# A two-layer graph network with experts on one core: edge bucketing laced into the first tile loop, a mask moved to ScalarE, one-plane position look-up, other scatter shares

## The chip, the cores and the metric

One core of a Trainium2 chip. The metric is the device time of one execution, in microseconds, as the median of the runs.

## The reference, cut to what matters

```python
# x: (3125, 256) float32; src, dst: (50000,), sorted by dst; edge_type_8, edge_weight: (50000,)
x = x + gnn0(layernorm(x), [src, dst], ...)  # x @ W, softmax over heads, gathered rows
x = x + ffn0(layernorm(x), edge_index0, ...) # h = x @ W_gat; segment softmax over 32768 edges
                                             # of their own + loops; scores -> top 2 of 4 experts
transformed = einsum('ni,rio->rno', layernorm(x), W_rel)          # 8 relations
msg = transformed[edge_type, src] * edge_weight[:, None]
x = x + relu(segment_sum(msg, dst, 3125))
x = x + ffn1(layernorm(x), ...)              # top 2 of 8 experts, MLP 256 -> 1024 -> 256
```

## The kernel before, in words

Nodes lie in 25 blocks of 128 (`NB = 25`; `NT = 26` tiles with padding), one node to a lane. The stages run in this order.

1. The first graph layer ("val"). The SyncE queue loads X, then three weight arrays (`attn_in`), then the four edge arrays of 50000 (`CC = 392` columns on 127 partitions plus a rest of 216, lines 412 to 414), then small parameters. VectorE forms two weight columns (lines 1399 to 1402), takes the statistics of 26 tiles, and normalizes tile after tile (line 1371). TensorE turns a tile (lines 952, 953) and multiplies it (line 969), ScalarE copies it out and stores it to `tab_val`, with two buffers.
2. The bucketing of the 50000 edges by destination block (`bucket_places`, `bucket_counts`). After the last tile of val, VectorE writes a one-hot row of the edges for each of 25 blocks (line 1178). TensorE sums them in 28 matmuls (line 921) for the totals, from which VectorE takes where each block starts (to line 1189). Then, block after block, TensorE makes two count matmuls of 392 columns (lines 934, 935), VectorE scans one (line 1196) and adds the other (line 1200). Line 1217 masks the 25 rows with the one-hots, line 1219 sums them, and each edge has its record's place.
3. GpSimd gathers 25 blocks of val rows; VectorE mixes them in five groups (`mix`), and ScalarE, TensorE and VectorE make the expert scores.
4. `edge_places`: a counting sort of the other 32768 edges, 256 columns (`CB`) in 32 groups of 8. VectorE writes one-hots of the lane (`lanes_of`, line 1245). In the main loop TensorE turns them (line 888), ScalarE copies them (`turned`, line 742), TensorE compares the edges of a column with each other (line 896), and VectorE multiplies the result by the strictly triangular matrix `before` (`masked`, line 1292). TensorE looks the position up in a high and a low part (`look_up`, lines 879, 880), 50 columns for each edge column; VectorE picks and sums them (`placed`, lines 1299, 1302). `place` (lines 1319, 1321), `place_values` on ScalarE (line 749) and line 904 on TensorE put the source ids in order. Of the 38 iterations, 6 to 31 have every part.
5. Expert layer 0 on TensorE (lines 1042, 1054), the segment scans of its edges, relation products (line 962), 416 gathers and sums (lines 608, 1082), expert layer 1.

GpSimd's queue is one list: the gathers of stage 3, then 392 scatters of the 50000 edge records (`scatter`, line 574), cut into four shares c1 to c4. Behind c1 (128) stand 25 scatters of segment starts, behind c2 (112) the 256 gathers of stage 4's sorted sources (line 590), behind c3 (56) 25 gathers of sums, and c4 (96) stands last. The main VectorE work behind expert layer 0 waits for the 256 gathers. SyncE loads the sorted records (line 484) at tile 23 of 26 of the relation products, once all of c4 has landed.

Of the kernel before, what the change touches and what calls it, by code (L numbers as in the profile page):

```python
# [14 lines left out]
P = 128  # L15
# [17 lines left out]
def graph_layers(nc, x, src, dst, etype, eweight, w_gat, attn_l, attn_r, w_score, att_src, att_dst, b_gat, ln_gamma,  # L33
# [41 lines left out]
    with ExitStack() as ctx:  # L75
# [55 lines left out]
        pad_rec = sb("pad_rec", [P, 32, ROW])  # L131
        adm5 = sb("adm5", [P, NT, SH + 1])
# [86 lines left out]
        chosen_pre = part(SAME + 8 * P, 8, 2 * NB)  # L219
        LANES = SAME + 8 * P + 16 * NB  # L220
# [132 lines left out]
        STAGES = [("val", BIG_TILES * 2, 32, NB), ("c1", 16, 16, 128), ("start", 16, 16, NB), ("c2", 16, 16, 112), ("src", 16, 16, CB),  # L353
                  ("c3", 16, 16, 56), ("sum", 16, 16, NB), ("c4", 16, 16, CC - 296), ("rel", 16, 16, TC)]
# [35 lines left out]
        def _(sp):  # L390
            sp.wait_ge(s("filled"), 1)
            sp.dma_start(X[:, 0:FULL, :], x[0:FULL * P, :].rearrange("(t p) d -> p t d", p=P)).then_inc(s("x_in"), 16)
# [17 lines left out]
            full, rest = EC // CC, EC % CC  # L410
            ohv, cnt, pk, di, si, ti, addr, wi = parts
            for o, i in ((di, dst), (si, src), (ti, etype), (wi, eweight)):
                sp.dma_start(o[0:full, :], i[0:full * CC].rearrange("(p c) -> p c", c=CC)).then_inc(s("edges_in_c"), 16)
                sp.dma_start(o[full:full + 1, 0:rest], i[full * CC:EC].rearrange("(o c) -> o c", o=1)).then_inc(s("edges_in_c"), 16)
# [226 lines left out]
        def _(act):  # L641
# [102 lines left out]
            def place_values(x):  # L744
# [112 lines left out]
        def _(pe):  # L857
            pe.wait_ge(s("consts"), 1)
            def edge_places():
# [11 lines left out]
                def look_up(g):  # L871
# [5 lines left out]
                    for q in range(8):  # L877
                        o = ps[4 + g % 2]
                        pe.matmul(o[:, q * 2 * NB:(q + 1) * 2 * NB], hot_turn[g % 2][:, q, :], pre_parts[:, g * 8 + q, :], start=True, stop=False)
                        mm = pe.matmul(o[:, (q * 2 + 1) * NB:(q + 1) * 2 * NB], same[g % 2][:, q, :], hot_blk[:, g * 8 + q, :], start=False, stop=True)  # L880
# [10 lines left out]
                def compare(g):  # L891
                    for half in range(2):
                        pe.wait_ge(s("turn_kept"), g * 2 + half + 1)
                        for q in range(4):
                            h = hot_turn[g % 2][:, half * 4 + q, :]
                            mm = pe.matmul(ps[2 + half][:, q * P:(q + 1) * P], h, h, start=True, stop=True)
# [19 lines left out]
            def bucket_counts():  # L916
# [11 lines left out]
                def counts(n, u, first):  # L928
                    if u == 3 and first:
                        pe.wait_ge(s("totals_read"), 1)  # L930
                    if not first:
                        pe.wait_ge(s("placed"), n - 3)
                    o = ohv[:, bass.ds(n, 1), :].rearrange("p a c -> p (a c)")
                    pe.matmul(ps[u][:, 0:CC], ones_b[:], o, start=True, stop=True)
                    pe.matmul(ps[4 + u][:, 0:CC], upto[:], o, start=True, stop=True).then_inc(s("block_sums"), 1)
                for u in range(4):
                    counts(u, u, True)
                with pe.Fori(1, NB // 4) as i:
                    for u in range(4):
                        counts(i * 4 + u, u, False)  # L940
# [929 lines left out]
```

## Time and profile before

| | |
|---|---|
| median of 3 runs | 2401.79 us (2400.41 to 2402.71) |
| the profiled execution | 2397.6 us, span 2395.7 us |
| busy: TensorE, VectorE, ScalarE, GpSimd | 73%, 49%, 21%, 55% of the span |

The shares are means over stages that differ: VectorE is nearly always busy from 120 us to 580 us and hardly at all from 1900 us on, where TensorE is busy all the time. Each stage is to be read by itself. A time such as "450.16" is microseconds from the start of the span.

### The profile page before, as it was taken

The numbers are of one execution on the slowest core, as the hardware profiler recorded it, in microseconds if no ns is written. First come the engines' busy times: TensorE is split into PE (matmuls) and PEld (weight loads), VectorE is DVE, ScalarE is ACT, GpSimd is POOL, SyncE is SP. The second block draws the span as 40 slices with busy tenths as digits, with TensorE's granted clock in tenths as the row PEclk, the third lists the DMA queues.
The fourth block names the chain that finished last, engine by engine and source line by source line (L and its number), as shares of the span: only waits on it lengthen the run. The fifth ranks groups of instructions, "written<-read, shape, count | busy, mean of one in ns | idle before, by whom it ended". The sixth has DMA issues, their size and how long they took to land.

```text
span 2395.7 us, 27572 instructions
## 1 busy us (share of the span) xinstructions
PE 1757.2 (73%) x7112; PEld 1176.2 (49%) x7112; DVE 1165.1 (49%) x2333; ACT 498.0 (21%) x1128; POOL 1325.1 (55%) x1312
## 2 busy tenths in 40 slices
PE   2722315556999999007998899888986299999996
PEld 2302314443687877003443343333335188888886
DVE  3397799998411111825554666666655711111110
ACT  1202434555222221001220000000001032333222
POOL 0116787777777777567504777777770033333332
PEclk9755556665999999558997655655565599999998
DMA  3401000001122221055634333333335256676664
GB/s 99 106 11 35 7 1 3 3 3 49 30 59 52 59 53 48 21 161 165 219 145 134 105 105 105 105 105 105 105 102 131 81 162 189 189 201 191 200 188 132
DMA packets 200588, 237.45 MB, mean 99 GB/s; under 512 B 65189, under 2 KB 161130, under 8 KB 200202
## 3 DMA queue, kind: packets, MB, share of 16 engines
q1 hardware_dynamic: 123722, 141.22, 18.5%
q0 software_dynamic: 56592, 78.82, 14.8%
q10 hardware_dynamic: 20208, 16.62, 2.2%
q8 instruction: 29, 0.48, 0.1%
q14 instruction: 37, 0.30, 0.0%
HBM read 167.19 MB, written 68.25 MB: 98 GB/s over the span
## 4 chain that ended last, share of the span: by engine, by line
PE 46%; DVE 24%; POOL 13%; issue 8%; DMA 6%; ACT 1%; DVEq 0%; SPq 0%; ACTq 0%; POOLq 0%
POOL arena L608 12%; PE psum L1116 9%; PE psum L1128 9%; PE psum L1054 7%; PE psum L962 7%; PE psum L1042 6%; DMA arena<-tab_rel,arena 3%; DVE pay L1321 3%; DVE got L1245 3%; PE psum L1082 2%; DVE arena L1292 2%; DVE arena L1480 2%; PE psum L969 1%; DMA tab_val<-rows 1%; DVE pay L1319 1%
## 5 line engine op out<-in xcount | busy, mean ns | idle before, releaser
L608 POOL DMA_INDIRECT arena<-tab_rel,arena x416 | 393.2, 945 | 225.2 <-issue 108.1
L1082 PE MATMUL psum<-arena,hot 128*128 128x256 f32 x832 | 456.6, 658 | 74.8 <-DMA arena<-tab_rel,arena 51.6
L574 POOL DMA_INDIRECT rec_c<-arena x392 | 421.4, 1075 | 119.5 <-issue 119.5
L1082 PEld LDWEIGHTS psum<-arena,hot 128*128 128x128 f32 x832 | 196.4, 292 | 335.2 <-DVE hot L1526 151.5
L590 POOL DMA_INDIRECT pay<-tab_src,src_sorted x256 | 243.3, 951 | 78.0 <-issue 78.0
L1526 DVE TENSOR_SCALAR hot<-psum,arena 128x128 f32<-128x128 f32 x416 | 170.2, 410 | 183.8 <-PE psum L1082 175.0
L630 POOL DMA_INDIRECT acc_out<-arena,slot_ids x64 | 101.9, 1592 | 283.2 <-DVE arena L1840 184.2
L1116 PE MATMUL psum<-arena 128*128 128x256 f32 x1024 | 228.8, 382 | 0.8 <-ACT arena L836 0.8
L1128 PE MATMUL psum<-arena 128*128 128x256 f32 x1024 | 226.3, 379 | 0.0
L1837 DVE TENSOR_TENSOR arena<-psum,arena 128x256 f32<-128x256 f32 x64 | 27.2, 424 | 376.7 <-PE psum L1128 376.7
L1116 PEld LDWEIGHTS psum<-arena 128*128 128x128 f32 x1024 | 196.3, 192 | 28.2 <-ACT arena L836 1.2
L1128 PEld LDWEIGHTS psum<-arena 128*128 128x128 f32 x1024 | 192.2, 190 | 24.8
L1547 DVE TENSOR_TENSOR arena<-arena,psum 128x256 f32 x416 | 171.7, 413 | 32.5 <-issue 26.3
L844 ACT ACTIVATE arena<-psum,arena 128x256 f32<-128x256 f32 x256 | 121.1, 473 | 308.3 <-PE psum L1116 308.2
L962 PE MATMUL psum<-arena,xTs 128*128 128x512 f32 x416 | 184.0, 596 | 0.0
L1520 DVE TENSOR_TENSOR arena<-psum,b 128x256 f32<-128x256 f32 x100 | 42.4, 424 | 287.2 <-PE psum L1054 287.2
L1042 PE MATMUL psum<-arena 128*128 (+1 forms) x640 | 178.3, 438 | 0.6 <-DVEq L1505 0.6
L1054 PE MATMUL psum<-arena 128*128 128x256 f32 x800 | 176.1, 379 | 0.8 <-DVE arena L1520 0.7
L1054 PEld LDWEIGHTS psum<-arena 128*128 128x128 f32 x800 | 151.9, 190 | 24.1 <-issue 1.1
L1042 PEld LDWEIGHTS psum<-arena 128*128 128x128 f32 x640 | 123.2, 193 | 50.4 <-issue 2.6
L620 POOL DMA_INDIRECT arena<-tab_tok,slot_ids x64 | 63.7, 996 | 129.8 <-DVEq L1823 110.2
L776 ACT ACTIVATE arena<-psum,b 128x320 f32<-128x320 f32 x160 | 84.1, 527 | 243.8 <-PE psum L1042 243.8
(349 smaller groups left out, 1966.4 us busy)
## 6 DMA issues: line engine op xcount, KB each, us to landing
arena<-in_L_ffn_W SPq DMA_DIRECT2D x64, 1024.0 KB, 5.5
tab_rel<-arena SPq DMA_DIRECT2D x104, 256.0 KB, 2.1
tab_y<-arena ACTq DMA_DIRECT2D x20, 640.0 KB, 3.4
arena<-tab_y SPq DMA_DIRECT2D x20, 640.0 KB, 9.0
arena<-tab_rel,arena POOLq DMA_INDIRECT x416, 2.7
rec_c<-arena POOLq DMA_INDIRECT x392, 2.1
arena<-in_L_ffn_W SPq DMA_DIRECT2D x8, 512.0 KB, 5.4
pay<-tab_src,src_sorted POOLq DMA_INDIRECT x256, 2.4
```

The costliest lines, as they stand in the source:

```text
L574: pool.indirect_dma_start(rec_c, bass.IndirectOffsetOnAxis(ap=pk[:, c, 3:4].bitcast(I32), axis=0), pk[:, c, :], None).then_inc(slot, 16)
L590: pool.indirect_dma_start(pay[:, c, :], None, tab_src, bass.IndirectOffsetOnAxis(ap=src_sorted[:, c:c + 1], axis=0)).then_inc(slot, 16)
L608: pool.indirect_dma_start(rel_rows[:, j % 16, :], None, tab_rel, bass.IndirectOffsetOnAxis(ap=index_rel[:, j:j + 1], axis=0)).then_inc(slo ...
L844: act.activation(hid[u][:, f, :], ps[1 + f % 4][:, 0:MP], ACT.Gelu, bias=mb1[u][:, f:f + 1]).then_inc(s("gelu_done"), 1)
L962: mm = pe.matmul(ps[2 + q][:, :], xTs[:, u, kt, :], wrel[:, kt, q * 512:(q + 1) * 512], start=(kt == 0), stop=(kt == KT - 1))
L1042: mm = pe.matmul(ps[(f * 2 + half) % 4][:, 0:HALF], w1v[0][u][:, kt, f * P:(f + 1) * P], XT[:, kt, bass.ds(g * GT + half * HALF, HALF)], s ...
L1054: mm = pe.matmul(ps[4 + a % 4][:, 0:D], hT[p][:, f, a * P:(a + 1) * P], w2v[0][u][:, f, :], start=(f == 0), stop=(f == F0 - 1))
L1082: pe.matmul(ps[q % 4][:, 0:D], hot[:, q % 4, :], rel_rows[:, w * 8 + q, :], start=True, stop=True).then_inc(s("rel_spread"), 1)
L1116: mm = pe.matmul(ps[1 + f % 4][:, 0:MP], w1v[1][u][:, k, f * P:(f + 1) * P], tokT[u][:, k, :], start=(k == 0), stop=(k == KT - 1))
L1128: mm = pe.matmul(y, hid[u][:, f, b * P:(b + 1) * P], w2v[1][u][:, f, :], start=(f == 0), stop=(f == F1 - 1))
L1526: tsc(hot[:, r, :], ps[7][:, 0:P], rec_sb[:, bass.ds(j, 1), 1], rec_sb[:, bass.ds(j, 1), 2] if weighted else None, ALU.is_equal, *([ALU.mu ...
L1547: tt(av, av, ps[r][:, 0:W], ALU.add).then_inc(s(f"{key}_added"), 1)
```

## The change

- **Loads.** `load_edges` cuts the 127 partitions of each edge array into 112 and 15, and the rest as before. The load of `dst` is issued ahead of X and has its own semaphore.
- **Order.** The one-hots and block starts are made ahead of everything of val; the count matmuls, scans and adds of one block go into each iteration of the val tile loops of TensorE and VectorE, with two PSUM pairs and two buffers instead of four. These loops are written out instead of being hardware loops. What needs the other three edge arrays follows behind line 1217's and 1219's work.
- **Mask.** TensorE first writes `before` into the PSUM bank (a matmul of the identity with it, 512 columns, one for each half group), the comparison is added to it, and ScalarE takes Relu(x - 1).
- **One plane.** The high and the low part of the position are added in PSUM by three matmuls of 25 columns for each edge column; `placed` picks from 200 columns instead of 400.
- **Shares.** c1 to c4 are 96, 96, 48, 152 instead of 128, 112, 56, 96.

```diff
-        for key, n in (("c1", 128), ("c2", 112), ("c3", 56), ("c4", CC - 296)):
+        for key, n in (("c1", 96), ("c2", 96), ("c3", 48), ("c4", CC - 240)):
...
+            even = full // 16 * 16
+            def load_edges(o, i, landed_on):
+                sp.dma_start(o[0:even, :], i[0:even * CC].rearrange("(p c) -> p c", c=CC)).then_inc(s(landed_on), 16)
+                sp.dma_start(o[even:full, :], i[even * CC:full * CC].rearrange("(p c) -> p c", c=CC)).then_inc(s(landed_on), 16)
+                sp.dma_start(o[full:full + 1, 0:rest], i[full * CC:EC].rearrange("(o c) -> o c", o=1)).then_inc(s(landed_on), 16)
+            load_edges(di, dst, "dst_in_c")
...
+            def masked(g):
+                for half in range(2):
+                    act.wait_ge(s("same_mm"), g * 2 + half + 1)
+                    act.activation(same[g % 2][:, half * 4:half * 4 + 4, :], ps[2 + half].rearrange("p (q l) -> p q l", q=4), ACT.Relu,
+                                   bias=neg_one[:, 0:1]).then_inc(s("same_ready"), 1)
             for g in range(CB // 8 + 6):
                 if g < CB // 8:
                     turned(g)
+                    masked(g)
...
-                        pe.matmul(o[:, q * 2 * NB:(q + 1) * 2 * NB], hot_turn[g % 2][:, q, :], pre_parts[:, g * 8 + q, :], start=True, stop=False)
-                        mm = pe.matmul(o[:, (q * 2 + 1) * NB:(q + 1) * 2 * NB], same[g % 2][:, q, :], hot_blk[:, g * 8 + q, :], start=False, stop=True)
+                        pe.matmul(o, hot_turn[g % 2][:, q, :], pre_parts[:, c, 0:NB], start=True, stop=False)
+                        pe.matmul(o, hot_turn[g % 2][:, q, :], pre_parts[:, c, NB:2 * NB], start=False, stop=False)
+                        mm = pe.matmul(o, same[g % 2][:, q, :], hot_blk[:, c, :], start=False, stop=True)
...
+                        pe.matmul(ps[2 + half].rearrange("p (q l) -> p q l", q=4), ident_b[:], before[:].unsqueeze(1).to_broadcast([P, 4, P]),
+                                  start=True, stop=False)
...
+            bucket_counts()
+            block_counts(0)
+            val_turn(0)
             pe.wait_ge(s("attn_weights"), 1)
+            for t in range(NT):
+                if t + 1 < NT:
+                    val_turn(t + 1)
+                if t + 1 < NB:
+                    block_counts(t + 1)
+                val_product(t)
...
+                if k == "val":
+                    for t in range(NT):
+                        if t + 2 < NT:
+                            norm(t + 2, t % 2, False)
+                        if t < NB:
+                            block_scan(t)
+                        if t > 0:
+                            block_settle(t - 1)
...
+            bucket_hots()
+            bucket_starts()
             dve.wait_ge(s("x_in"), 32)
             dve.wait_ge(s("attn_in"), 48)
```

## Rows read from the trace of the kernel before

**Rows 1.** The page's chain that ended last, shares by line.

```profile
POOL arena L608 12%; PE psum L1116 9%; PE psum L1128 9%; PE psum L1054 7%; PE psum L962 7%; PE psum L1042 6%; DMA arena<-tab_rel,arena 3%; DVE pay L1321 3%; DVE got L1245 3%; PE psum L1082 2%; DVE arena L1292 2%; DVE arena L1480 2%; PE psum L969 1%; DMA tab_val<-rows 1%; DVE pay L1319 1%
```

**Rows 2.** Timeline of the start-up: start us, us, engine, line, what.

```profile
19.66 7.80 SPq L414 DMA_DIRECT2D arena<-in_src  x1
18.75 0.42 DVE L1401 TENSOR_TENSOR arena<-wg_sb,ar_b 128x256 f32<-128x256 f32 x1 [12.73 <-DMA wg_sb<-in_L_gnn_weight]
35.06 0.74 DVE L1371 TENSOR_SCALAR xn<-X,mean,rstd 128x256 f32<-128x256 f32 x2
```

**Rows 3.** Timeline of VectorE in the bucketing.

```profile
89.59 0.53 DVE L1169 TENSOR_SCALAR arena<-arena 128x392 int32<-128x392 int32 x1
...
115.38 1.84 DVE L1196 TENSOR_TENSOR_SCAN arena<-psum,bz 128x392 f32<-128x392 f32 x2
...
150.44 10.37 DVE L1217 TENSOR_TENSOR arena<-arena 128x9800 f32<-128x9800 f32 x1
...
181.04 0.18 DVE L1416 TENSOR_TENSOR share<-left,got 128x20 f32<-128x20 f32 x1 [0.35 <-DVE arena L1223]
```

**Rows 4.** Timeline of one block's counts, scan and add, granted clock 0.50.

```profile
132.51 0.59 DVE L1200 SCALAR_TENSOR_TENSOR arena<-arena,badj,psum 128x392 f32 x1
133.03 0.96 DVE L1196 TENSOR_TENSOR_SCAN arena<-psum,bz 128x392 f32<-128x392 f32 x1
133.55 0.54 PE L935 MATMUL psum<-arena,upto 128*128 x1
```

**Rows 5.** Windows, L969 alone: window, its length, PE busy, PEld busy, PEclk, DMA share, GB/s.

```profile
70.00:75.00 5.00, 3.58 (x8) 2.34 (x8) 0.50 0.77 62
90.00:95.00 5.00, 3.67 (x14) 2.22 (x13) 1.00 0.24 80
```

**Rows 6.** Timeline of GpSimd, its first gather.

```profile
106.38 1.16 POOL L564 DMA_INDIRECT got<-tab_val,ends  x1 [100.84 <-issue]
```

**Rows 7.** Timeline of VectorE in the sort: iterations 6 and 32, its end.

```profile
371.45 1.22 DVE L1245 TENSOR_TENSOR got<-arena,psum 128x1024 bf16<-128x1024 bf16 x1
...
553.65 1.28 DVE L1292 TENSOR_TENSOR arena<-psum,before 128x512 bf16<-128x512 f32 x2
...
580.40 0.42 DVE L1340 TENSOR_SCALAR src_sorted<-psum 128x256 int32<-128x256 f32 x1 [2.26 <-PE psum L904]
```

**Rows 8.** Groups by line, 352 to 581 us: count, busy us, mean ns, idle before.

```profile
L574 POOL DMA_INDIRECT rec_c<-arena x157 | 150.3, 957 | 47.9 <-issue 47.9
L749 ACT ACTIVATE pay<-pay,src_mid 128x128 f16<-128x128 f16 x256 | 78.2, 387 | 55.5 <-DVE pay L1319 55.5
...
L1292 DVE TENSOR_TENSOR arena<-psum,before 128x512 bf16<-128x512 f32 x64 | 41.0, 681 | 0.9 <-PE psum L896 0.9
...
L742 ACT CAST got<-psum 128x512 bf16<-128x512 f32 x64 | 34.4, 589 | 93.4 <-PE psum L888 93.4
...
L1299 DVE TENSOR_TENSOR arena<-psum,arena 128x400 f32<-128x400 f32 x32 | 18.0, 563 | 0.0
```

**Rows 9.** Window in the sort: PE, PEld, DVE, ACT, POOL busy, PEclk, DMA share, GB/s.

```profile
480.00:490.00 10.00, 6.08 (x49) 4.11 (x47) 9.72 (x13) 4.96 (x15) 7.56 (x9) 0.50 0.03 3
```

**Rows 10.** Timeline of GpSimd's source gathers and of who waits for them.

```profile
590.73 0.99 POOL L590 DMA_INDIRECT pay<-tab_src,src_sorted  x1 [0.30 <-issue]
...
910.85 0.94 POOL L590 DMA_INDIRECT pay<-tab_src,src_sorted  x1 [0.30 <-issue]
...
958.01 2.29 DVE L1553 TENSOR_TENSOR arena<-arena,pay 128x1024 f32<-128x1024 f32 x1 [4.17 <-DMA tab_y<-arena]
```

**Rows 11.** Group of GpSimd's c4 (1056.5 to 1185 us).

```profile
L574 POOL DMA_INDIRECT rec_c<-arena x96 | 98.7, 1028 | 29.3 <-issue 29.3
```

**Rows 12.** Timeline around c4 and the load behind it.

```profile
1056.74 0.99 POOL L574 DMA_INDIRECT rec_c<-arena  x1 [0.30 <-issue]
...
1260.33 0.32 SPq L484 DMA_DIRECT2D arena<-rec_c  x1
...
1273.51 0.52 DVE L1740 CAST arena<-arena 128x416 int32<-128x416 f32 x1
```

More of the change, by code:

```diff
@@ L409, in _ @@
                 sp.dma_start(o, i, allow_slow_non_contiguous=True).then_inc(s("attn_in"), 16)
[L410 to L414, printed above, removed]
+            for o, i in ((si, src), (ti, etype), (wi, eweight)):
+                load_edges(o, i, "edges_in_c")
             for c, v in ((0, dst), (1, src)):
@@ L926, in bucket_counts, with block_counts @@
                 count(CC // w - 1, False, True).then_inc(s("totals"), 1)
[L928 to L940, printed above, removed]
-                counts(NB - 1, 0, False)
+            def block_counts(n):
+                o = parts[0][:, n, :]
+                if n == 1:
+                    pe.wait_ge(s("totals_read"), 1)
+                if n >= 2:
+                    pe.wait_ge(s("placed"), n - 1)
+                pe.matmul(ps[4 + n % 2 * 2][:, 0:CC], ones_b[:], o, start=True, stop=True)
+                pe.matmul(ps[5 + n % 2 * 2][:, 0:CC], upto[:], o, start=True, stop=True).then_inc(s("block_sums"), 1)
             def tiles(k, weights):
@@ L987, in tiles, with val_turn, val_product @@
                 both(NT // 2 - 1, False, True)
-            pe.wait_ge(s("attn_weights"), 1)
-            tiles("val", wg_sb)
+            bucket_counts()
+            def val_turn(t):
+                pe.wait_ge(s("xn_val"), t + 1)
+                if t >= 2:
+                    pe.wait_ge(s("xT_val"), t - 1)
+                for k2 in range(KT):
+                    mm = pe.transpose(ps[t % 2][:, k2 * P:(k2 + 1) * P], xn[:, t % 2, k2 * P:(k2 + 1) * P], ident[:])
+                mm.then_inc(s("tp_val"), 1)
+            def val_product(t):
+                pe.wait_ge(s("xT_val"), t + 1)
+                if t >= 2:
+                    pe.wait_ge(s("val_copied"), t - 1)
+                    pe.wait_ge(s("left_copied"), t - 1)
+                for kt in range(KT):
+                    mm = pe.matmul(ps[2 + t % 2][:, 0:D + 2 * HEADS], xTs[:, t % 2, kt, :], wg_sb[:, kt, :], start=(kt == 0), stop=(kt == KT - 1))
+                mm.then_inc(s("prod_val"), 1)
+            block_counts(0)
+            val_turn(0)
+            pe.wait_ge(s("attn_weights"), 1)
+            for t in range(NT):
[4 more added lines that the diff above has]
+                val_product(t)
             pe.wait_ge(s("val_copied"), NT)
-            bucket_counts()
             pe.wait_ge(s("placed"), NB)
@@ L1172, in bucket_places, with bucket_starts @@
                 ch(dve.tensor_copy(bh, addr))
[L1173 to L1179 removed]
+                for b in range(NB):
+                    tsc(ohv[:, b, :], bh, iota_blk[:, b:b + 1], None, ALU.is_equal).then_inc(s("hot_blocks"), 1)
+            def bucket_starts():
+                w = BW
                 dve.wait_ge(s("totals"), 1)
@@ L1285, in edge_places @@
                 dve.sem_inc(s("segments_known"), 1)
-                def masked(g):
-                    for half in range(2):
-                        dve.wait_ge(s("same_mm"), g * 2 + half + 1)
-                        if g >= 2 and half == 0:
-                            dve.wait_ge(s("pos_mm"), g - 1)
-                        tt(same[g % 2][:, half * 4:half * 4 + 4, :], ps[2 + half].rearrange("p (q l) -> p q l", q=4),
-                           before[:].unsqueeze(1).to_broadcast([P, 4, P]), ALU.mult).then_inc(s("same_ready"), 1)
                 def placed(g):
```

84 lines of the change are left out of this document (35 added, 49 removed).

## The prediction

> **What bounds the kernel now.** I read the page's chain that ended last first [rows 1]. Most of it is TensorE in the expert layers and GpSimd's relation gathers (line 608), which the change does not touch. The touched parts are its VectorE lines: 1245, 1292, 1319 and 1321 of the sort, 1480 behind it. So the kernel is a row of stages, and a microsecond taken from VectorE ahead of 580 us is a microsecond of the whole, as long as GpSimd's long queue does not become the later one. Then the timelines. At the start VectorE waits for weights until 18.75, and the first tile is normalized at 35.06 [rows 2]. Tiles follow every (89.59 - 35.06) / 24 = 2.27 us. The bucketing has VectorE from 89.59 to 181.04: 25.8 us to the block starts, 35 us of scans, 30.6 us of line 1217 and what follows it [rows 3]. The sort's full iterations last (553.65 - 371.45) / 26 = 7.01 us, and it ends at 580.40 [rows 7]. In a window of it VectorE is busy 97%, TensorE 61% at 1.2 GHz, ScalarE 50% [rows 9].
>
> **Start.** The one-hots and block starts take 25.8 us [rows 3], less about 1.4 for two operations that move behind line 1217: 24.4. They can begin when `dst` has landed. Its load is now SyncE's first, issued near 4 us, and I take 8 us as landed, an estimate. For the bound: an edge load of 127 partitions holds the queue for 7.80 us [rows 2]; if the cut changes nothing, `dst` lands near 14. The Trainium skill (DMA: Bandwidth & Descriptors, on how many engines a transfer uses) says the count is the largest up to 16 that divides the outer dimension: one for 127, 16 for 112, 15 for 15. Row and rule agree on 127; no run here shows the others. By the rule the sum stands, by the 14 it is 6 us more. So the starts are known at 32.4, and X and the weights, even some microseconds later than 18.75, are hidden behind that. From there it is 35.06 - 18.75 = 16.3 us to the first norm [rows 2]: 48.7, or 13.6 later than now. This is the price of the change. VectorE idles in most of it while TensorE makes the totals.
>
> **The laced loop.** Each iteration has one ring: the scan (0.96), the add (0.59), then TensorE's two counts, which wait for that add because there are two PSUM pairs. From an add's start at 132.51 its end is 133.10 and the counts end at 134.09, so 0.99 [rows 4]. Together 2.54 us at 1.2 GHz; with the counts at 2.4 GHz about 2.2. The norm (about 0.4) fits in while TensorE counts. TensorE's own list: the product takes 3.58 / 2 = 1.79 us a tile at 1.2 GHz and 3.67 / 3.5 = 1.05 at 2.4 [rows 5]; with counts and two transposes, an estimate, 3.2 and 1.9. What is queued behind the counts' new wait is the product of the tile before, and ScalarE's copy and store wait for that. So the tile costs 2.2 if the clock stays up and 3.2 if it stays down. The clock was at both levels in val [rows 5]; TensorE has more to do now, so I take 2.5, nearer to the fast end. The first scan is at 49.7, the last add ends 25 x 2.5 + 1 later, at 113.2. Line 1217 now starts at 150.44 [rows 3], so 37.2 earlier, less the 1.4 that moved: 35.8 gained (43 at 2.2, 18 at 3.2).
>
> Are the gathers there? The first now starts 106.38 - 89.59 = 16.8 us behind VectorE's last norm [rows 3, 6]. After, that norm is at 107 and the gather at 124, ten gathers of 1.25 and a landing bring the first group at about 140. The mix is ready at 113.2 + 30.6 + 1.4 = 145. This cover is 5 us; if it is gone, the mix starts late by the difference.
>
> **The sort.** VectorE loses the mask: 41.0 / 32 = 1.28 us an iteration, 1.2 of it start to start. The pick of 400 columns takes 563 ns and one of 512 columns 681, so 1.05 ns a column: 200 fewer save 0.21, and as much again in the sum behind it (line 1302) [rows 8]. 7.01 - 1.62 = 5.39; 26 iterations save 42, the first six and the last six about 5 together. ScalarE has 78.2 / 32 + 34.4 / 32 = 3.52 us an iteration; the mask is bounded by its own copy of the same 512 columns, 589 ns [rows 8], so 1.07 more: 4.6, and 5.2 with the time in which it waits for the comparison. TensorE: 6.08 of 10 us is 4.3 an iteration at 1.2 GHz [rows 9]; two matmuls of 512 columns add 0.85 there and eight small ones 0.3: 5.4. All three come close to 5.4, so I take 4 us off for waits on each other: 43 gained.
>
> The skill speaks against the mask's new place (ScalarE: Activation LUTs, rules for kernel authors): for relu, "Use VectorE, not ScalarE". By the same page's formula a 512-column operation with a pointer bias is 0.71 us, where the row of the copy has 0.59. ScalarE would then be at 4.8 an iteration, and the sum would not move while VectorE has 5.4; if ScalarE comes to set the pace, the third rival's time holds. The page also has Relu in every table set, so that no table load would come between.
>
> **GpSimd's list.** A scatter costs (150.3 + 47.9) / 157 = 1.262 us [rows 8]. c1 and c2 lose 48: 60.6 us. c2 ends at 590.73 now [rows 10], after at 590.7 - 35.8 - 60.6 = 494. The sorted sources are known at 580.4 - 78.8 = 502. The 256 gathers take 320 us [rows 10] and end at 825 with their landing; line 1553 wants them at 958.01 - 78.8 = 879. With the old shares they would end at 878, so the cover is 54 us, and its use is small. c3 ends before its follower can start. c4 has 152: at (98.7 + 29.3) / 96 = 1.333 [rows 11] they take 203 us from 1056.74, so to 1259.4 in today's times, 1261.5 with the landing, and SyncE wants them at 1260.33 [rows 12]. The cover there, 76 us, is used up. SyncE would stall 1 us; late next are its stores of tile 23's relation rows, which have a tile of slack, and the sorted records, used at 1273.51. I take 1 us, between 0 and 8.
>
> **Sum.** -35.8 - 43 + 1 = -77.8. The profiled execution goes from 2397.6 to 2319.8. It lies 4.2 below the median of the runs, so 2324.0 there.
>
> **Rivals.**
> 1. All three covers hold and the clock stays up: 43 + 47 gained, 2312. For it: TensorE gets denser. Against: it wants every hand-over in the sort free.
> 2. The laced loop runs at TensorE's 3.2 us: 18 gained instead of 35.8, 2342. For it: the 0.50 window of val [rows 5]. Against: with 3.2 us of work in 3.2 us TensorE was never left at the lower level in the expert layers.
> 3. The sort is paced by ScalarE or TensorE at about 5.9: 31 + 2 gained there instead of 43, 2334. For it: the three sums above. `dst` landing at 14 comes to 2330.
> 4. The lacing gives nothing, because the 13.6 us late start and a late left table eat it, and the mix waits for GpSimd: G of the first part falls to 10, 2350.
> 5. Slower: c4. SyncE's wait at tile 23 is for all 152. Each 0.1 us on a scatter puts 15 us on the path, behind at most some 7 us of slack. From (77.8 + 7) / 152 = 0.56 us more, 1.89 us each, the kernel is slower; at 2.4 us, 2401.8 - 77.8 + 152 x 1.07 - 7 = 2480. For it: the relation stores run beside them, and c4's scatters are dearer than the others already, 1.333 to 1.262. Against: that is all they are.
>
> **Chances and range.** The forecast, within 6 us, 0.37; rival 1 0.2; rival 2 0.12; rival 3 0.19; rival 4 0.07; rival 5 0.03; a gain within 0.2% of nothing, 0.02. The range reaches from 2306 (rival 1, with waits a little shorter) to 2348 (short of rival 4). Changes of 0.2% and more can be told from none here. Faster 0.95, same 0.02, slower 0.03.
>
> **What would show it.** Right: the first norm near 48.7; norms 2.2 to 2.6 apart with adds between them; line 1217's work at 112 to 115; the mix at 143 to 147; full iterations of the sort at 5.4 to 5.6 with VectorE over 95% busy; the sorted sources at 500; expert layer 0 of the same length; SyncE's load of the sorted records within 2 us of c4's last landing. Wrong: totals on TensorE that take another time alone than at the side of nothing; VectorE idle in the sort ahead of the pick (it waits for the look-up, and that for ScalarE); idle VectorE ahead of the mix; a gap on TensorE at relation tiles 24 and 25.

## The result, and the profile after

The changed kernel takes 2301.68 us (median of 4 runs, 2300.21 to 2302.95) beside 2401.1 us of the kernel before on the same chip: ratio 0.9587, 95% interval 0.9570 to 0.9604. That is faster, as forecast, but 22 us faster than the 2324.0 of the forecast and 4 below its range. The profiled execution takes 2301.5 us with a span of 2299.8, so 96.1 less than before, where the sum said 77.8. So 18.3 us of gain were not seen.

To find them I compared the same points of both traces, in order of time.

| point (start, us) | before | forecast | after | gained |
|---|---|---|---|---|
| first norm of val | 35.06 | 48.7 | 46.87 | -11.8 |
| line 1217 (now 1237) | 150.44 | 113.2 | 99.98 | 50.5 |
| first mix | 181.04 | 145 | 132.19 | 48.9 |
| sorted sources | 580.40 | 502 | 484.17 | 96.2 |
| sum of the edge messages wants the gathers | 958.01 | 879 | 860.18 | 97.8 |
| SyncE loads the sorted records | 1260.33 | 1182.5 | 1163.57 | 96.8 |

So the bucketing gave 13 more than its 35.8, the sort gave 47.4 (mix to sources, 96.2 - 48.9) instead of 43, c4 cost nothing, and behind 1164 us hardly anything moved (96.8 gained there, 96.1 at the end). The rows, against those of [rows 2, 3]: timeline of the changed kernel's start and of VectorE in the bucketing (start us, us, engine, line, what, idle before and its releaser).

```profile
6.69 0.52 DVE L1203 TENSOR_SCALAR arena<-arena 128x392 int32<-128x392 int32 x1 [0.68 <-DMA arena<-in_dst]
...
28.55 0.53 DVE L1213 TENSOR_REDUCE bnum<-psum 128x25 f32<-128x350 f32 x1 [13.80 <-PE psum L937]
...
46.87 0.73 DVE L1384 TENSOR_SCALAR xn<-X,mean,rstd 128x256 f32<-128x256 f32 x2
...
99.98 10.37 DVE L1237 TENSOR_TENSOR arena<-arena 128x9800 f32<-128x9800 f32 x1
```

`dst` is there and used at 6.69 (I had taken 8), and VectorE stands idle 13.80 us for TensorE's totals. Then the laced loop, one tile of it, with TensorE and VectorE in one timeline; this answers to [rows 4]:

```profile
60.34 0.97 DVE L1228 TENSOR_TENSOR_SCAN arena<-psum,bz 128x392 f32<-128x392 f32 x1 [0.28 <-PE psum L951]
...
61.23 0.60 DVE L1232 SCALAR_TENSOR_TENSOR arena<-arena,badj,psum 128x392 f32<-128x392 f32 x1
...
61.75 0.41 DVE L1384 TENSOR_SCALAR xn<-X,mean,rstd 128x256 f32<-128x256 f32 x1
61.88 0.10 PEld L950 LDWEIGHTS psum<-arena,ones_b 128*128 128x128 bf16 x1 [0.71 <-DVE arena L1232]
61.89 0.34 PE L950 MATMUL psum<-arena,ones_b 128*128 128x392 bf16 x1 [0.47 <-ACT rows L686]
...
62.06 0.33 PE L951 MATMUL psum<-arena,upto 128*128 128x392 bf16 x1
...
62.43 0.97 DVE L1228 TENSOR_TENSOR_SCAN arena<-psum,bz 128x392 f32<-128x392 f32 x1 [0.28 <-PE psum L951]
```

The ring is there as described: scan, add, counts, scan, and a tile takes 62.43 - 60.34 = 2.09 us. The releaser of the count is printed as ScalarE's copy, but the weight load of the count (the PEld row) waited 0.71 us for the add of line 1232, and the count starts 0.01 us behind it. The two counts take 0.34 and 0.33 us at a granted clock of 1.00, 2.4 GHz; at 0.50, 1.2 GHz, one took 0.54 [rows 4]. The windows say the same for the whole loop (window, its length, PE, PEld, DVE, ACT, POOL busy, PEclk, DMA share, GB/s), against [rows 5]:

```profile
60.00:65.00 5.00, 4.05 (x22) 2.99 (x21) 4.17 (x8) 1.82 (x7) 0.00 (x0) 1.00 0.16 53
70.00:75.00 5.00, 3.81 (x20) 2.75 (x21) 4.17 (x9) 1.83 (x7) 0.00 (x0) 1.00 0.17 55
90.00:95.00 5.00, 3.88 (x20) 2.55 (x19) 4.45 (x8) 2.04 (x9) 0.00 (x0) 1.00 0.24 80
```

The granted clock is 1.00 in every window from 45 to 95 us. Before it was 0.71, 0.50 and 0.77 in the three windows from 65 to 80.

The sort, for [rows 7]: one iteration of VectorE.

```profile
343.43 2.28 DVE L1336 TENSOR_TENSOR pay<-split_f,psum 128x2048 f16<-128x2048 f32 x1
345.63 1.22 DVE L1268 TENSOR_TENSOR got<-arena,psum 128x1024 bf16<-128x1024 bf16 x1
346.76 0.36 DVE L1314 TENSOR_TENSOR arena<-psum,arena 128x200 f32<-128x200 f32 x1
347.15 0.36 DVE L1317 TENSOR_REDUCE arena<-arena 128x8 f32<-128x200 f32 x1
347.43 1.21 DVE L1334 TENSOR_TENSOR pay<-split_f,psum 128x1024 f16<-128x1024 f32 x1
348.56 2.28 DVE L1336 TENSOR_TENSOR pay<-split_f,psum 128x2048 f16<-128x2048 f32 x1
```

5.13 us without a gap; every fourth iteration has the split as well, and over four they are (365.08 - 343.43) / 4 = 5.41 apart, by the starts of line 1336. The groups of 303 to 485 us (count, busy us, mean ns, idle before), against [rows 8]:

```profile
L756 ACT ACTIVATE pay<-pay,src_mid 128x128 f16<-128x128 f16 x256 | 77.9, 390 | 6.9 <-DVE pay L1334 6.9
...
L761 ACT ACTIVATE arena<-psum,neg_one 128x512 bf16<-128x512 f32 x64 | 41.8, 685 | 11.9 <-PE psum L912 11.6
...
L749 ACT CAST got<-psum 128x512 bf16<-128x512 f32 x64 | 34.0, 584 | 46.2 <-PE psum L902 46.0
...
L907 PE MATMUL psum<-before,ident_b 128*128 128x512 bf16 x64 | 29.2, 456 | 0.0
```

ScalarE's mask takes 685 ns, its busy time is (77.9 + 41.8 + 34.0) / 32 = 4.8 us an iteration, and it still has about 0.6 to spare.

Last GpSimd, against [rows 10, 11, 12]: the end of c2, then c4's group (958.5 to 1158 us), then SyncE's load.

```profile
480.13 0.96 POOL L581 DMA_INDIRECT rec_c<-arena  x1 [0.30 <-issue]
484.17 0.42 DVE L1353 TENSOR_SCALAR src_sorted<-psum 128x256 int32<-128x256 f32 x1 [2.26 <-PE psum L920]
484.92 1.09 POOL L597 DMA_INDIRECT pay<-tab_src,src_sorted  x1 [3.83 <-DVEq L1354]
```

```profile
L581 POOL DMA_INDIRECT rec_c<-arena x152 | 152.3, 1002 | 46.3 <-issue 46.3
```

c2 ends just ahead of the sorted sources, and GpSimd waits 3.83 us for them. c4 takes (152.3 + 46.3) / 152 = 1.307 us a scatter; its last starts at 1156.33, so it no longer decides the load at 1163.57.

One thing of the page misleads. Its chain now reads:

```profile
PE 33%; POOL 25%; DVE 21%; issue 12%; DMA 6%; ACT 2%; DVEq 0%; POOLq 0%; ACTq 0%; SPq 0%
POOL arena L615 12%; POOL pay L597 11%; PE psum L1150 10%; PE psum L1162 9%; PE psum L972 7%; DMA arena<-tab_rel,arena 5%; DVE pay L1336 3%; DVE got L1268 3%; PE psum L1116 2%; POOL rec_c L581 2%; DVE arena L1504 1%; POOL arena L603 1%; PE psum L1035 1%; DVE arena L1239 1%; PE psum L979 1%
```

Against [rows 1], GpSimd's source gathers (L597) have come in with 11%, and expert layer 0 has gone. The reason is a single wait, printed in VectorE's timeline as released by a scatter:

```profile
860.18 2.29 DVE L1577 TENSOR_TENSOR arena<-arena,pay 128x1024 f32<-128x1024 f32 x1 [3.55 <-DMA rec_c<-arena]
```

That line waits for the stores of tab_y and for the gathers' slots. Scatters of c3 use the same semaphores, and one of them landed last before 860; the gathers themselves were issued by 805.5. The last store of tab_y was issued at 856.7, and such a store takes 3.5 us to land (median): that is 860.2, and this is what the line waited for, as before [rows 10]. Had the gathers been late, the 97.8 us of gain at this line would not be there.

### The profile page after: what moved, and what is told of

It is laid out like the page before. It is cut to its first block, busy times and chain, and to the rows that moved or that the text cites. A ratio compares the mean times of both kernels' runs of the same rounds, so it can differ in the third digit from the quotient of the medians.

```text
span 2299.8 us, 27921 instructions
## 1 busy us (share of the span) xinstructions
PE 1714.2 (75%) x7432; PEld 1162.8 (51%) x7432; DVE 1114.8 (48%) x2270; ACT 535.2 (23%) x1192; POOL 1316.4 (57%) x1312
## 4 chain that ended last, share of the span: by engine, by line
PE 33%; POOL 25%; DVE 21%; issue 12%; DMA 6%; ACT 2%; DVEq 0%; POOLq 0%; ACTq 0%; SPq 0%
POOL arena L615 12%; POOL pay L597 11%; PE psum L1150 10%; PE psum L1162 9%; PE psum L972 7%; DMA arena<-tab_rel,arena 5%; DVE pay L1336 3%; DVE got L1268 3%; PE psum L1116 2%; POOL rec_c L581 2%; DVE arena L1504 1%; POOL arena L603 1%; PE psum L1035 1%; DVE arena L1239 1%; PE psum L979 1%
## 5 line engine op out<-in xcount | busy, mean ns | idle before, releaser
L1116 PE MATMUL psum<-arena,hot 128*128 128x256 f32 x832 | 443.4, 641 | 88.3 <-DMA arena<-tab_rel,arena 69.4
L615 POOL DMA_INDIRECT arena<-tab_rel,arena x416 | 393.3, 946 | 155.7 <-issue 97.8
L581 POOL DMA_INDIRECT rec_c<-arena x392 | 410.4, 1047 | 119.5 <-issue 119.5
L597 POOL DMA_INDIRECT pay<-tab_src,src_sorted x256 | 243.8, 952 | 81.5 <-issue 77.7
L1162 PEld LDWEIGHTS psum<-arena 128*128 128x128 f32 x1024 | 192.6, 191 | 24.4
L1544 DVE TENSOR_TENSOR arena<-psum,b 128x256 f32<-128x256 f32 x100 | 42.5, 425 | 287.1 <-PE psum L1088 287.1
## 6 DMA issues: line engine op xcount, KB each, us to landing
arena<-tab_y SPq DMA_DIRECT2D x20, 640.0 KB, 10.4
```

Source lines behind the costliest of these rows:

```text
L581: pool.indirect_dma_start(rec_c, bass.IndirectOffsetOnAxis(ap=pk[:, c, 3:4].bitcast(I32), axis=0), pk[:, c, :], None).then_inc(slot, 16)
L597: pool.indirect_dma_start(pay[:, c, :], None, tab_src, bass.IndirectOffsetOnAxis(ap=src_sorted[:, c:c + 1], axis=0)).then_inc(slot, 16)
L615: pool.indirect_dma_start(rel_rows[:, j % 16, :], None, tab_rel, bass.IndirectOffsetOnAxis(ap=index_rel[:, j:j + 1], axis=0)).then_inc(slo ...
L1116: pe.matmul(ps[q % 4][:, 0:D], hot[:, q % 4, :], rel_rows[:, w * 8 + q, :], start=True, stop=True).then_inc(s("rel_spread"), 1)
L1162: mm = pe.matmul(y, hid[u][:, f, b * P:(b + 1) * P], w2v[1][u][:, f, :], start=(f == 0), stop=(f == F1 - 1))
```

## The experiments

Three theories for the unexpected 11 us of the loop and the clock that stayed up. T1: the counts make TensorE denser, and that keeps the clock. T2: the uncut loads had stalled the val stores, and those stalls let the clock fall; the cut took them away. T3: the hardware loops made gaps, and the written-out loops do not. Then a price for each part, and the two covers of GpSimd. Ratios, and differences to the kernel before, stand against that kernel in the same group of runs (2400.7 to 2402.1 us). Differences to the changed kernel are to its 2301.68, which comes from another group, so a microsecond of them can be the group's.

**1. The cut loads alone, in the kernel before.**

```diff
-                sp.dma_start(o[0:full, :], i[0:full * CC]...)
+                sp.dma_start(o[0:even, :], i[0:even * CC]...)
+                sp.dma_start(o[even:full, :], i[even * CC:full * CC]...)
```

> The kernel before with only the four edge loads cut into 112, 15 and 1 partitions, in their old place. Theory T2 (the uncut loads, each 6.2 to 7.9 us of the SyncE queue, delay the val stores, and those stalls let TensorE's clock fall): the granted clock is 1.00 from 60 to 90 us, no val store takes over 2 us, the first val loop ends 5 to 8 us earlier than before (VectorE's bucketing starts at 82 to 85 instead of 89.59), and the whole gives 2393 to 2397. Theory T1 (in a loop without counts TensorE has too few columns, and the clock falls whatever the loads do): the clock still shows 0.50 to 0.85 in windows of 60 to 90, the bucketing starts at 88 to 90, and the whole is within 3 us of 2401.

Measured: 2390.26 us, ratio 0.9956 (0.9940 to 0.9973), 10.4 less. VectorE's last val norm is at 80.1 instead of 89.3. Its windows:

```profile
50.00:55.00 5.00, 3.71 (x13) 2.71 (x13) 0.46 (x2) 1.97 (x8) 0.00 (x0) 0.59 0.16 53
55.00:60.00 5.00, 4.87 (x18) 3.48 (x16) 1.19 (x3) 1.85 (x7) 0.00 (x0) 0.72 0.16 53
60.00:65.00 5.00, 4.12 (x18) 2.88 (x18) 1.24 (x3) 2.15 (x10) 0.00 (x0) 1.00 0.25 86
...
70.00:75.00 5.00, 4.12 (x18) 2.88 (x18) 1.24 (x3) 2.15 (x10) 0.00 (x0) 1.00 0.27 92
```

The run is almost 3 us faster than T2's band. ScalarE waits for val stores only twice now, at 47.6 and 50.4 us, for 2.5 us together; before it waited eight times between 44 and 84 us, for 11.5 us. SyncE's queue says why, first before, then with the cut:

```profile
61.11 14.36 SPq L421 DMA_DIRECT2D b<-in_L_ffn_b  x14
75.51 0.64 SPq L426 DMA_DIRECT2D rec_c<-pad_rec  x1
```

```profile
40.89 0.64 SPq L428 DMA_DIRECT2D rec_c<-pad_rec  x1
```

Before, the four uncut loads keep it until 43.5, the small loads of block ends behind them until 56, so that the 14 loads of expert parameters are issued at 61.1 to 75.5 and the padding and zeros at 75.5 and 76.2, in the middle of the val loop. With the cut they are issued at 29.0 to 40.9, 40.9 and 41.6. These transfers can't be behind all of the stalls before: four of the eight waits, 6.6 of the 11.5 us, end by 60.5, ahead of the first of them. What SyncE has out at that time are the last uncut load and the loads of block ends, which the cut moves ahead of the loop as well (to 17.1 to 24.1); no run takes these two apart. From 60 us on the clock is 1.00 with no counts in the loop, three tiles in 5 us, 1.67 a tile. T1's condition, that the clock falls in the plain loop whatever the loads do, is false. A dip at 50 to 60 us stays; runs 13 and 14 are about it.

**2. The changed kernel with uncut loads**: the same edit the other way round.

> The changed kernel with its edge loads uncut again (127 partitions and a rest). Under T2 the clock falls below 0.9 in windows between 45 and 90 us and the laced loop goes back to about the 2.5 us a tile of the forecast, on top of a dst that lands 6 us later: 2314 to 2320. Under T1 the laced loop keeps clock 1.00 and 2.1 us a tile, and only the late dst shows: 2305 to 2309.

Measured: 2313.80 us, ratio 0.9636 (0.9620 to 0.9652), 12.1 more than the changed kernel. `dst` is used at 14.89, the first norm is at 55.1, and the 25 tiles from the first to the last norm take 109.5 - 55.1 = 54.4 us where they take 48.3 with cut loads. In the profiled executions the kernel is 14.1 longer. ScalarE shows the stall, and VectorE when `dst` came:

```profile
67.14 0.16 ACT L681 COPY left_all<-psum 128x4 f32 x1 [4.27 <-DMA tab_val<-rows]
```

```profile
14.89 0.52 DVE L1202 TENSOR_SCALAR arena<-arena 128x392 int32<-128x392 int32 x1 [8.88 <-DMA arena<-in_dst]
```

The parameters are issued from 58.5, padding and zeros at 72.9 and 73.8, and ScalarE waits 4.27 us for a val store just behind the one and 3.98 (at 82.4) behind the other. The clock falls to 0.92 and 0.73 at 80 to 90 us, and stays at 1.00 in all windows from 60 to 80, around and behind the first stall. So T2 holds for the time, 6 us in the loop and 8 at the start, but its own band is not reached: it expected about 2.5 us a tile. From the first scan to line 1217's work (56.58 to 114.28) it takes 57.7 us, 2.3 a tile, where the changed kernel takes 51.6 and the forecast had 63.5. Of T1 this much may be true, that the laced loop loses the clock less under stalls (the plain one had 0.50).

**3. Written-out val loops in the kernel before.** TensorE's and VectorE's `Fori` over the val tiles become Python loops, nothing else.

> The kernel before with the val loops of TensorE and VectorE written out instead of hardware loops, nothing else. Theory T3 (the loops' own branches and register waits hold the tiles, and their gaps let the clock fall): the val loop takes under 1.9 us a tile where no load stalls it, the bucketing starts 4 us or more earlier, 2394 to 2398. Under T1 and T2 nothing moves: bucketing starts at 88.5 to 90.5, the whole within 3 us of 2401.

Measured: 2400.88 us, ratio 0.9994 (0.9985 to 1.0004), the last norm at 91.6. T3 is out.

**4. The changed kernel without the lacing.** Loads, mask, plane and shares as changed; one-hots, counts, scans and adds behind the last tile as before.

> The changed kernel without the lacing: cut loads with dst ahead, mask on ScalarE, one plane and new shares, but one-hots, totals, scans and adds after the last val tile as before. My steps: the order of work is worth about 45 to 50 us of the 99.4, all of which reach the end, since GpSimd's gathers are what the mix waits for in neither order: 2345 to 2350. The rival (GpSimd and the DMAs behind the edge stage would have hidden part of it, so that less than 30 us reach the end): under 2332.

Measured: 2342.62 us, ratio 0.9758 (0.9742 to 0.9774). The lacing is worth 40.9 us on top of the rest. Line 1235, as 1237 in the changed kernel, starts at 143.1 instead of 100.0, the mix at 173.7 instead of 132.2, and all of it reaches the end: nothing on GpSimd hid it. The run is a little below its band, because the cut loads had already given what I had put down to the order of work: the sort's 47.9 (run 6) and the 10.4 of run 1 make 58.3, and the run is 58.1 faster than the kernel before.

**5. The mask alone.** In the kernel before: the constant matmul ahead of the comparison, and in `masked`, now on ScalarE,

```diff
-                        tt(same[g % 2][...], ps[2 + half]..., before[:]..., ALU.mult)
+                    act.activation(same[g % 2][...], ps[2 + half]..., ACT.Relu, bias=neg_one[:, 0:1])
```

> The kernel before with only the mask moved: the constant matmul, Relu on ScalarE, no mask on VectorE. By my step VectorE loses 41.0 / 32 = 1.28 us an iteration (1.2 start to start), so the sort ends 35 to 38 us earlier: 2363 to 2367. Rival (ScalarE or TensorE then sets the pace at 5.9 an iteration): 2370 to 2376, with VectorE idle ahead of the pick.

Measured: 2372.03 us, ratio 0.9875 (0.9858 to 0.9891), 29.6 less. That looks like the rival, but the trace says otherwise. From the segment ends (355.9) to the sorted sources (548.3) it is 192.4 us, where it was 352.1 to 580.4, so 228.3: 35.9 gained, as by my step. Then GpSimd takes part of it back. With the old shares its source gathers run from 596.2 to 914.6, and the sum gathers behind c3 start at 999.5, 16.6 us behind SyncE's store of the sums (982.9), where 10.3 us lay between them before (1015.2 to 1025.5). So 6 us were lost to the scatters of c3, a cover that I had costed at nothing; in run 7 it is more.

**6. The one plane alone.** `pre_parts`' two halves added in PSUM by three matmuls of 25 columns, `placed` on 200 columns, in the kernel before.

> The kernel before with only the one-plane look-up. By my step 0.42 us an iteration, 13 us in 32 iterations: 2387 to 2390. Rival (the eight more small matmuls a group cost TensorE what VectorE saves, since the pick waits for them): 2395 to 2402.

Measured: 2389.50 us, ratio 0.9952 (0.9935 to 0.9968), 12.1 less; segment ends to sorted sources 215.8 us, 12.5 less. Runs 5 and 6 together make 35.9 + 12.5 = 48.4 in the sort, and both at once (run 4: 344.7 to 525.1) make 47.9. They add up; no engine but VectorE set the pace.

**7. The changed kernel with the old shares** (128, 112, 56, 96).

> The changed kernel with the old shares 128, 112, 56, 96. From the run with the mask alone (same old shares): 363 us from the first scatter to the first source gather and 84.9 us from the last source gather to the first sum gather. Here the first scatter is at 180.6, so the gathers would run from 543.6 to 862 and the sum gathers start at 947 instead of 927.7: 19 us later, 2319 to 2323. By my own step (a cover that is just used up, gathers that end before they are wanted) it would be 2302 to 2306.

Measured: 2321.64 us, ratio 0.9664 (0.9648 to 0.9680), 20.0 more. The gathers run from 544.9 to 863.3 and the sum gathers start at 948.6 instead of 927.7. The line that uses the gathers now does wait for them:

```profile
865.75 2.29 DVE L1577 TENSOR_TENSOR arena<-arena,pay 128x1024 f32<-128x1024 f32 x1 [8.42 <-DMA pay<-tab_src,src_sorted]
```

So the shares are not nearly free, as my step had them: without them a fifth of the gain is lost.

**8. More in c4.** c3 32, c4 168 in the changed kernel.

> The changed kernel with 16 scatters more in c4 (168) and 16 fewer in c3 (32). c4's last scatter starts at 1156.33 now and SyncE wants all of them at 1163.57. If my fifth rival's mechanism holds at this place, 16 x 1.31 = 21 us less the 5 to 7 of slack come onto the path: 2315 to 2318, with SyncE's load of the sorted records at about 1179. If the two slots of relation rows and what lies behind hide it, 2302 to 2306.

Measured: 2308.91 us, ratio 0.9613 (0.9597 to 0.9629), 7.2 more, between the two bands and in neither. SyncE's queue, first of the changed kernel, then of this one:

```profile
1136.33 26.67 SPq L494 DMA_DIRECT2D tab_rel<-arena  x15
1163.57 0.32 SPq L491 DMA_DIRECT2D arena<-rec_c  x1
1164.51 19.53 SPq L494 DMA_DIRECT2D tab_rel<-arena  x12
```

```profile
1136.23 25.06 SPq L494 DMA_DIRECT2D tab_rel<-arena  x14
1178.63 0.32 SPq L491 DMA_DIRECT2D arena<-rec_c  x1
1179.00 11.07 SPq L494 DMA_DIRECT2D tab_rel<-arena  x12
```

The load is 15.1 us late, as expected, but the last 12 stores then take 11.07 us instead of 19.53, because they had been waiting for their rows and now the rows wait for them. 8.5 of the 15.1 us come back there, and the first relation gather is 6.9 late. The fifth rival's mechanism is real, at 1.3 us a scatter behind some 14 us of slack (5 to 7 of SyncE's, 8 of the stores).

**9. Statistics ahead of the block starts.** The first of my attempts to win the 13.80 us of idle VectorE.

```diff
             bucket_hots()
-            bucket_starts()
...
                 ch(dve.reciprocal(rstd[:], var[:]))
+                if k == "val":
+                    bucket_starts()
```

> The changed kernel with the block starts behind the attention weights and the tile statistics instead of ahead of them, so that VectorE does these while TensorE makes the totals (it stands idle 13.80 us there). The first norm moves from 46.87 to 35 or 36, 11 to 12 us earlier. If the val stores are then not disturbed: 2289 to 2291. If the pad transfer at 41 to 45 us and the loads behind it now fall among the first val stores and stall the laced loop, as in the run with cut loads and no lacing (clock 0.59 and 0.72 at 50 to 60 us): 2293 to 2297.

Measured: 2294.78 us, ratio 0.9557 (0.9541 to 0.9573), 6.9 less. The first norm is at 39.5, not 35: VectorE now waits 6.04 us for the val weights, until 20.73. The loop takes 48.4 us as before and the clock is 1.00 throughout, though one val store is late:

```profile
49.66 0.16 ACT L682 COPY left_all<-psum 128x4 f32 x1 [2.06 <-DMA tab_val<-rows]
```

At 2.09 us a tile the loop has room for that. The time lies in the second band, but by luck: the gain is smaller than expected for another reason than either theory named.

**10. The same with the padding stores behind the last norm.** `sp.wait_ge(s("xn_val"), NT)` ahead of SyncE's stores of padding and zeros.

> The same, and SyncE issues the two stores of padding and zeros only when VectorE has made its last val norm. If these stores are what disturbs the first tiles, this is 3 to 6 us faster than the run without it: 2287 to 2291, no clock below 0.95 before 85 us. If they are not, or if they now collide with the val gathers as much, the two runs are equal within 2 us.

Measured: 2296.79 us, ratio 0.9560 (0.9544 to 0.9576). Equal, as the second case. The loop gains nothing (48.0 us against 48.4, since it had absorbed the late store), and now the two stores, issued at 88.8 and 89.5, stand in the way of what follows: ScalarE waits 4.56 us for a val store, until 98.35, and the mix's second group 2.49 us for its gathers.

**11. The ring.**

```diff
-                        if t < NB:
-                            block_scan(t)
                         if t > 0:
                             block_settle(t - 1)
+                        if t < NB:
+                            block_scan(t)
```

> The changed kernel with VectorE adding block t-1 before it scans block t. In the changed kernel a tile takes 2.09 us: add 0.60, counts and hand-over 0.60, scan 0.89. If that ring sets the pace, the counts now run beside the scan and a tile takes VectorE's own list, 1.78 to 1.9 us: 5 to 7 us less, 2294 to 2297. If TensorE's list or the val stores set the pace, 2300 to 2303.

Measured: 2292.81 us, ratio 0.9545 (0.9530 to 0.9561), 8.9 less. A tile in its timeline of both engines:

```profile
60.24 0.62 DVE L1232 SCALAR_TENSOR_TENSOR arena<-arena,badj,psum 128x392 f32<-128x392 f32 x1
...
60.78 0.97 DVE L1228 TENSOR_TENSOR_SCAN arena<-psum,bz 128x392 f32<-128x392 f32 x1
60.92 0.10 PEld L950 LDWEIGHTS psum<-arena,ones_b 128*128 128x128 bf16 x1 [0.34 <-DVE arena L1232]
...
61.66 0.39 DVE L1384 TENSOR_SCALAR xn<-X,mean,rstd 128x256 f32<-128x256 f32 x1
...
61.97 0.62 DVE L1232 SCALAR_TENSOR_TENSOR arena<-arena,badj,psum 128x392 f32<-128x392 f32 x1
```

The counts run beside the scan, VectorE has no gap, and a tile takes 61.97 - 60.24 = 1.73 us. So the ring set the 2.09: TensorE, ScalarE and the stores can all go at 1.73. The 25 tiles take 40.6 us.

**12. Both, with the statistics first of all.** Run 11, and on VectorE: one-hots, tile statistics, then the attention columns and the block starts while ScalarE takes the root.

> The same order in the loop, and VectorE makes the tile statistics first, then the attention columns of the weights (for which it waited until 20.73 in the run with the starts moved), then the block starts, all of it ahead of its wait for ScalarE's root. The first norm at 32 to 34 instead of 46.87, 13 to 15 us less, and the 5 to 7 of the loop: 2280 to 2284. If the gathers' cover in front of the mix (5 us) or the val stores beside the other loads take part of it back: 2285 to 2290.

Measured: 2285.19 us (2281.82 to 2286.67), ratio 0.9510 (0.9494 to 0.9526), 16.5 less than the changed kernel, at the fast end of the second band. The first norm is at 35.9 (the statistics wait for X until 19.25), but the tiles take 45.2 us instead of the 40.6 of run 11. ScalarE's timeline and two windows show why:

```profile
52.48 0.16 ACT L682 COPY left_all<-psum 128x4 f32 x1 [2.42 <-DMA tab_val<-rows]
```

```profile
50.00:55.00 5.00, 2.32 (x10) 1.64 (x11) 2.82 (x5) 1.27 (x6) 0.00 (x0) 0.89 0.20 55
55.00:60.00 5.00, 5.00 (x23) 3.90 (x22) 3.02 (x6) 1.70 (x7) 0.00 (x0) 0.77 0.16 53
```

**13 and 14. Where the padding stores go.** In run 12's kernel they stand behind the last norm (13), or right behind the edge loads, ahead of the parameters (14).

> The version with statistics first and the add ahead of the scan, with the two stores of padding and zeros issued only after VectorE's last val norm. If these stores cause the stall at 50 us (ScalarE waits 2.42 us, clock 0.89 and 0.77), the clock stays at 1.00 from 45 us on and line 1237's work comes 4 to 5 us earlier (80 to 81 instead of 85.1); the end gains that, 2280 to 2282, unless the stores then delay the gathers as much, as they seemed to in the run with the starts moved (2285 to 2288). If the stall comes from the tiles themselves, the clock falls again at 50 to 60 us.

> The same version with these two stores issued right behind the edge loads, ahead of the loads of block ends and parameters, so that they run while TensorE makes the totals. If they cause the stall: line 1237's work at 80 to 82, and 2280 to 2283. If the big parameter loads (1024 and 512 KB, issued behind them) then reach into the first tiles as well, there is no gain: 2284 to 2287.

Measured: 2283.30 us, ratio 0.9507 (0.9491 to 0.9523), and 2282.12 us (2281.41 to 2283.72), ratio 0.9502 (0.9487 to 0.9518). The same windows in run 13:

```profile
50.00:55.00 5.00, 4.95 (x26) 3.25 (x24) 5.00 (x10) 2.26 (x10) 0.00 (x0) 1.00 0.24 80
55.00:60.00 5.00, 4.96 (x26) 3.27 (x24) 5.00 (x10) 2.19 (x9) 0.00 (x0) 1.00 0.25 83
```

The dip is gone in both, line 1237's work starts at 80.5 and 80.4 instead of 85.1, and the spans are 4.3 and 4.8 us shorter. The medians are 1.9 and 3.1 lower, within what the runs of one kernel scatter, so the last step is shown by the trace and not by the times. Run 13 lies between its two bands, run 14 in its first. The order of run 14 is the fastest seen, 19.6 us below the changed kernel.

## Why the prediction was wrong, step by step

**Start.** "I take 8 us as landed": `dst` was used at 6.69, and one-hots and starts took 23.9 instead of 24.4. The first norm came 1.8 earlier than 48.7. My bound for an uncut load, near 14, was right: 14.89 in run 2. The Trainium skill (DMA: Bandwidth & Descriptors, on how many engines a transfer uses) has one engine for 127 partitions and 16 for 112. The traces show no engine count, but they agree with it in time: run 2 puts 8.2 us between the two landings. The row of 7.80 us in [rows 2] I misread a little. It is line 414, the load of the one-partition rest; the load of 127 partitions ahead of it (line 413) is issued in 0.25, and what follows it in the queue is held. With the cut, every issue of `src`, type and weight takes 0.25 to 0.5 us, where the rest behind an uncut load took 5.8 to 7.9.

**The laced loop.** This is the step that failed: "I take 2.5, nearer to the fast end". It measured 2.09. Over 25 tiles that is 10.3 of the 13 us missed there. The ring itself was right, and its value at 2.4 GHz, "about 2.2", nearly so. The error was to mix into it a clock that falls, read from val [rows 5], without asking why it fell there. The falls had a cause that the change removed, at least in part. The queue stands for 7.80 us behind an uncut load [rows 2]; that pushed the parameters and the padding, 1024 KB and 832 KB in the largest pieces, to 61 to 78 us, where the later four of the eight late val stores fall (4.9 of 11.5 us). The earlier four fall beside the last uncut load and the loads of block ends, which it pushed back too. The stalls emptied TensorE, and the clock went. Run 1 shows it without any lacing (10.4 us for the cut alone, clock 1.00), run 2 shows it from the other side. But run 2 also shows that this is only half: with the uncut loads back, the loop is 6 us longer, and still some 6 us shorter than the 63.5 from first scan to line 1217 that I had forecast. That half I would have missed without the cut too: the laced loop kept 2.4 GHz in all but two windows even then, and its ring is 2.09 and not 2.2. In the changed kernel the late start helps as well: padding and zeros are issued at 41.8 and 42.5 us, and the first val store only at 51.5; that was luck. In the prediction the cut had a price only through `dst`; for the other three arrays I costed it at nothing, with no word on what was queued behind them on SyncE.

**The sort.** VectorE's 5.39 an iteration measured 5.41, and the prices of the two parts, 1.2 and 0.42 an iteration, were met alone (35.9 and 12.5 us over the stage) and together (47.9). "All three come close to 5.4, so I take 4 us off" was wrong: ScalarE had 4.8, TensorE had 3.6 instead of my 5.4 (busy 99.7 us of the 150 from 325 to 475), at a granted clock of 0.82 there; I had taken its 4.3 from the one window at 0.50, where the kernel before had 0.65 over its full iterations, and VectorE never waited once the look-up was under way. The loss from waits that I subtracted was a guess, and no row stood for it.

**The mask's place.** The mask took 685 ns on ScalarE, a little above the copy of the same 512 columns (584) and near the 0.71 of the formula in the Trainium skill (ScalarE: Activation LUTs). Its "Use VectorE, not ScalarE" (rules for kernel authors) is about the cost of one operation per element. Here VectorE's version cost 681 ns [rows 8], the same, and moving it gave 29.6 us alone, since VectorE was 98% busy and ScalarE half idle.

**GpSimd's list.** c2's end was forecast at 494 and came at 481, the 13 us by which the bucketing was better; the gathers, the last issued at 805.5, end some 50 us ahead of their use at 860, near the forecast's 54. But "with the old shares they would end at 878, so the cover is 54 us, and its use is small" was wrong by its size: 20.0 us. I looked at who waits for the gathers and not at what is queued behind them on GpSimd: c3's scatters, then the sum gathers. In run 7 the gathers are only 5.7 us late for their use (SyncE stores the sums at 923.09, against 917.36), but the sum gathers start at 948.6, 21 us late. That did not enter the total, since the shares were changed. c4 cost 0 instead of 1, at 1.307 a scatter instead of 1.333, and it would have cost 1.3 us for each further one only beyond some 14 us of slack, where I had 7.

**The rivals.** Rival 1, all covers hold and the clock stays up, is what happened; I gave it 0.2 and 2312, because I took 2.2 and a cover of the gathers that would just hold, and forgot the earlier `dst`. Its own gains, 43 and 47, came out as 48.9 and 47.4, and the profiled execution lay 0.2 below the median, not 4.2, which is 4 of the 22 us. With 2.09 and the first norm 1.8 earlier it would have been 2307. The others (TensorE's 3.2, ScalarE's pace, a mix that waits for GpSimd) are excluded by the loop's 2.09 and run 11, by the groups of the sort, and by the mix, which started 0.34 us behind line 1246.

Left open: how much the denser loop adds to the clock's holding. Runs 1 and 9 come nearest to a test. Both issue padding and zeros near 41 us and have late val stores near 50 (2.5 us in two waits, 2.06 in one); the plain loop falls to 0.59 and 0.72 behind them, the laced one stays at 1.00. But in run 12 the clock falls with counts in the loop too (2.42 us, 0.89 and 0.77), so counts alone do not keep it. Nor do the runs part the uncut loads' own transfers from what they push back.

## What to carry to other kernels

Where a stage shows a clock that falls, find the stall ahead of each fall before carrying the low clock into the cost of the new stage; here transfers beside the stores were a cause, and the change moved them. A subtraction for "waits on each other" needs a row; when each engine's own list fits, the longest list is the forecast. Ask of every transfer that becomes cheaper what stands behind it in its queue, and where that will now land. Once an edit makes a loop short of one resource, write down its ring and try the other order of the two operations in it: two lines swapped were worth 8.9 us.

## What the runs showed of the hardware that was not expected

- With the val stores undisturbed, TensorE keeps 2.4 GHz in a loop in which it is busy 4.12 of 5 us. After a stall of the stores of 2.4 us (run 12) it goes through windows of 0.89 and 0.77; after 2.06 in run 9 it stays at 1.00.
- A transfer on another queue is enough for that stall: 832 KB of padding and 702 KB of zeros, issued by SyncE at 41.7 and 42.4 us, held ScalarE's 130 KB stores at 50 us in run 12, with the DMA engines' share at 1.09 from 45 to 50 us; issued behind the loop or earlier (runs 13, 14), they did not.
- A 512-column Relu from PSUM with a bias pointer takes 685 ns on ScalarE, and the product mask on VectorE took 681.
- The scatters cost 1.262 us in a quiet stage and 1.307 beside the relation stores, and some take far longer beside a long VectorE operation: in the changed kernel one scatter takes 13.43 us (269.20 to 282.63) while VectorE's scan of 6400 columns runs for 13.49 (268.37 to 281.86), and five more take 2.3 to 4.3 us under the operations behind it. The kernel before shows the same at 318 to 351 us. This coincidence is in both traces; no run tests it.
